# A gated attention and expert layer: the turn of the normalized rows half a step later, values ahead of the gate, and work of the first experts' weights moved

**Profile.** The page is one execution under the profiler, slowest core; times in us unless marked ns, Lnnn a source line. Parts: engine busy times, 40 slices in busy tenths (PEclk is TensorE's granted clock), DMA queues, the critical chain, the costliest instruction groups (busy, mean ns, idle before and its releaser), DMA issues.

```text
span 349.2 us, 9528 instructions
## 1 busy us (share of the span) xinstructions
PE 321.7 (92%) x3364; PEld 300.7 (86%) x3364; DVE 260.8 (75%) x706; ACT 195.6 (56%) x369; POOL 139.7 (40%) x181
## 2 busy tenths in 40 slices
PE   6599998999899967999999999999999999999980
PEld 6467776767679967999999999999999999999980
DVE  2666898987798953568988798888788888975560
ACT  1798888778877250663465346535643563366330
POOL 2433378755767872131233124312332233033302
PEclk9699999999999996999999999999999999999996
DMA  6999743164239245175295293572348233223212
GB/s 174 318 298 314 234 158 104 64 224 157 93 98 318 89 95 116 20 220 146 30 256 132 70 267 61 135 229 30 62 101 261 30 62 76 43 33 61 48 15 30
DMA packets 35309, 46.03 MB, mean 132 GB/s; under 512 B 3151, under 2 KB 31055, under 8 KB 35151
## 3 DMA queue, kind: packets, MB, share of 16 engines
q1 hardware_dynamic: 24456, 30.57, 29.3%
q0 software_dynamic: 7088, 9.51, 15.0%
q10 hardware_dynamic: 3735, 5.55, 5.0%
HBM read 29.49 MB, written 16.13 MB: 131 GB/s over the span
## 4 chain that ended last, share of the span: by engine, by line
PE 68%; DVE 12%; ACT 8%; issue 4%; DMA 3%; POOL 2%; SPq 0%; DVEq 0%; POOLq 0%; ACTq 0%
PE bank L1141 28%; PE bank L1155 19%; PE bank L1162 10%; PE bank L982 4%; ACT probs L511 4%; ACT probs L501 3%; PE bank L1057 2%; PE bank L1007 2%; DVE bn L597 2%; PE bank L1025 1%; DMA x_all<-x 1%; PE bank L1045 1%; PE bank L1034 1%; DVE x_all L649 1%; DVE q_t L630 1%
## 5 line engine op out<-in xcount | busy, mean ns | idle before, releaser
L569 ACT ACTIVATE hid_parts<-bank,b_in_now 128x256 fp32r<-128x256 f32 x152 | 66.4, 509 | 113.9 <-PE bank L1141 113.9
L453 POOL DMA_INDIRECT out<-y_sb,dest_i x38 | 64.2, 1691 | 152.3 <-DVE y_sb L897 146.5
L1141 PE MATMUL bank<-xs_t,w_in_sb 128*128 128x256 f32 x912 | 111.9, 281 | 0.0
L1141 PEld LDWEIGHTS bank<-xs_t,w_in_sb 128*128 128x128 f32 x912 | 109.4, 188 | 0.0
L1155 PE MATMUL bank<-w_out_sb,hid_parts 128*128 128x256 f32 x608 | 80.4, 285 | 0.0
L1155 PEld LDWEIGHTS bank<-w_out_sb,hid_parts 128*128 128x128 f32 x608 | 75.4, 190 | 0.0
L881 DVE TENSOR_TENSOR hid_parts<-hid,hid_parts 128x512 fp32r<-128x512 f32 x76 | 50.8, 687 | 27.3 <-ACT hid L569 27.3
L569 ACT ACTIVATE hid<-bank,b_in_now 128x256 f32<-128x256 f32 x152 | 67.1, 522 | 0.0
L1162 PE MATMUL bank<-w_out_sb,hid_parts 128*128 128x256 f32 x304 | 43.6, 287 | 0.0
L1162 PEld LDWEIGHTS bank<-w_out_sb,hid_parts 128*128 128x128 f32 x304 | 40.0, 194 | 0.1
L375 POOL DMA_INDIRECT slot_rows<-pay,slot_i x32 | 36.0, 1126 | 9.7 <-issue 6.3
(11 more groups left out here) (127 smaller groups left out, 365.7 us busy)
## 6 DMA issues: line engine op xcount, KB each, us to landing
w_in_raw<-w_in SPq DMA_DIRECT2D x6, 1024.0 KB, 5.9
w_out_raw<-w_out SPq DMA_DIRECT2D x6, 1024.0 KB, 9.8
xs<-slot_rows SPq DMA_DIRECT2D x20, 260.0 KB
slot_rows<-pad SPq DMA_DIRECT2D x17, 260.0 KB, 3.3
w_in_raw<-w_in ACTq DMA_DIRECT2D x2, 1024.0 KB, 7.4
out<-x_all SPq DMA_DIRECT2D x8, 256.0 KB, 4.9
w_out_raw<-w_out ACTq DMA_DIRECT2D x2, 1024.0 KB, 7.5
keys_raw<-keys_dram SPq DMA_DIRECT2D x8, 240.0 KB, 10.2
```

The costliest lines, as they stand in the source:

```text
L453: pool.indirect_dma_start(out=out, out_offset=bass.IndirectOffsetOnAxis(ap=dest_i[:, s:s + 1], axis=0), in_=y_sb[:, s, :], in_offset=None, ...
L569: ins = act.activation(out[:, 2 * m + k, :], HB[m][:, k * SLOT:(k + 1) * SLOT], ACT.Gelu, bias=b_in_now[i][:, 2 * m + k:2 * m + k + 1])
L1141: ins = pe.matmul(HB[m // 2][:, (m % 2) * SLOT:(m % 2 + 1) * SLOT], w_in_sb[i][:, w_part, c, m * P:(m + 1) * P], xs_t[:, x_part, c, :], st ...
```

**Old kernel.**

| what | value |
|---|---|
| time, median of 3 runs | 352.07 us (350.81 to 352.09) |
| the profiled execution | 351.17 us, span 349.2 us |
| TensorE busy | 321.7 us (92% of the span) |
| VectorE busy | 260.8 us (75%) |
| ScalarE busy | 195.6 us (56%) |
| GpSimd busy | 139.7 us (40%) |
| mean granted TensorE clock | 0.971 of full speed |

**Task.**

```python
x = x + tanh(g_xattn) * xattn(layernorm(x), ctx, ctx, mask, W_out, scale, log_C)
x = x + tanh(g_ffn) * ffn(layernorm(x), W_gate, W_in, b_in, W_out, b_out)

def xattn(query, key, value, mask, W_out, scale, log_C):   # 8 x 256 queries, 120 keys, 16 heads of 16
    u = einsum('hbqd,hbkd->hbqk', q, k) * scale / sqrt(16)
    logits = where(mask, -inf, tanh(u) * exp(log_C))
    return einsum('hbqk,hbkd->hbqd', softmax(logits), v) @ W_out.T   # heads joined first

def ffn(x, W_gate, W_in, b_in, W_out, b_out):              # 2048 rows of 256, 8 experts, top 2, hidden 1024
    top_w, top_idx = top_k(x @ W_gate, 2)
    top_w = softmax(top_w)
    for e in range(8):
        h = gelu(x @ W_in[e] + b_in[e])
        out += combine[..., e] * (h @ W_out[e] + b_out[e])
    return out
```

**Change tried.** The turn of batch b's rows for the gate moves from the end of step b+1 to step b+2, behind the second half of the scores, and ScalarE's copy of it moves behind the first exp. TensorE does the first half of the values ahead of the gate, of the query turn and of the projection, and in that half the weighted values come ahead of the head sums. VectorE's statistics and normalization of later batches move, one of them a step later. The four subtractions that make the low parts of expert 0's weights go from VectorE (steps 5 to 7) to GpSimd (steps 4 to 7). ScalarE's cast of expert 1's first weights moves ahead of the last copy of values. VectorE's subtractions of expert 1's second weights move behind the output rows of tile 0, and the bias times the row weights is computed ahead of the output rows, in all tiles. SP reads its counts from the plan before it waits for the sends. In the second tile the turn of the third tile's slots comes behind the low rows instead of ahead of them. No computation is added or taken away.

```diff
--- before.py
+++ after.py
@@ -292,12 +292,16 @@
             sp.dma_start(w_out_raw[0][:, :, :], w_out_view[2]).then_inc(w_out_in[0], 16)
             sp.wait_ge(plan_done, 1)
             end_with_pad(sp, 0, pad_out)
-            for i in range(PAYS):
-                sp.wait_ge(sent[i], sent_by(i, B))
-
-            def load_slots(e):
+
+            def all_sent():
+                for i in range(PAYS):
+                    sp.wait_ge(sent[i], sent_by(i, B))
+
+            def load_slots(e, filled=None):
                 first = sp.value_load(plan[0:1, bass.ds(e, 1)], min_val=0, max_val=MAXT)
                 count = sp.value_load(plan[0:1, bass.ds(e + 3 * E, 1)], min_val=1, max_val=NB)
+                if filled is not None:
+                    filled()
                 with sp.Fori(0, count) as t:
                     sp.wait_ge(pad_out, e * 16 + 16)
                     sp.wait_ge(xs_free, first + t + 1)
@@ -310,14 +314,14 @@
                 sp.dma_start(w_in_raw[i][:, :, :], w_in_view[e + 2]).then_inc(w_in_in[i], 16)
                 sp.dma_start(w_out_raw[i][:, :, :], w_out_view[e + 2]).then_inc(w_out_in[i], 16)
 
-            def slots_then(e, i, weights=True, more=True):
-                first = load_slots(e)
+            def slots_then(e, i, weights=True, more=True, filled=None):
+                first = load_slots(e, filled)
                 if more:
                     end_with_pad(sp, e + 1, pad_out)
                 if weights:
                     next_weights(e, i, first)
 
-            slots_then(0, 0, weights=False)
+            slots_then(0, 0, weights=False, filled=all_sent)
             load_slots(1)
             end_with_pad(sp, 2, pad_out)
             sp.wait_ge(next_low, 2 * DC)
@@ -381,15 +385,32 @@
                         if choose_next and k == 0 and s == ST - 1:
                             choice(b + 1)
 
+            def first_low(piece):
+
+                c = piece % 2
+                if piece < 2:
+                    pool.wait_ge(w_in_high, 1)
+                    raw, high, low = w_in_raw[0][:, c, :], w_in_sb[0][:, 0, c, :], w_in_sb[0][:, 1, c, :]
+                else:
+                    pool.wait_ge(w_out_high, 1)
+                    half = slice(c * HP, (c + 1) * HP)
+                    raw, high, low = (w_out_raw[0][:, half, :], w_out_sb[0][:, 0, half, :],
+                                      w_out_sb[0][:, 1, half, :])
+                ins = pool.tensor_tensor(low, raw, high, ALU.subtract)
+                if piece == 3:
+                    ins.then_inc(w_split, 1)
+
             def step(b):
                 if 0 <= b - 2:
                     choice(b - 2)
+                if 4 <= b < B:
+                    first_low(b - 4)
                 if 0 <= b - 1 < B:
                     rstd(b - 1, mv2, ve2, mv2_done, ve2_done, rstd2, rstd2_done)
                 if 0 <= b - 2:
-                    send(b - 2, b + 3 if b + 3 < B else None)
-                elif b + 3 < B:
-                    rstd(b + 3, mv1, ve1, mv1_done, ve1_done, rstd1, rstd1_done)
+                    send(b - 2, b + 2 if b + 2 < B else None)
+                elif b + 2 < B:
+                    rstd(b + 2, mv1, ve1, mv1_done, ve1_done, rstd1, rstd1_done)
 
             rstd(0, mv1, ve1, mv1_done, ve1_done, rstd1, rstd1_done)
             rstd(1, mv1, ve1, mv1_done, ve1_done, rstd1, rstd1_done)
@@ -401,7 +422,6 @@
                     pool.affine_select(out=part, in_=part, compare_op=ALU.not_equal, fill=1.0,
                                        base=-(c * PH * ST + s), pattern=[[-ROWS, RG], [-ST, PH], [0, DH]],
                                        channel_multiplier=1).then_inc(sel_done, 1)
-            rstd(2, mv1, ve1, mv1_done, ve1_done, rstd1, rstd1_done)
             step(0)
 
             pool.memset(ones[:, :], 1.0).then_inc(pool_step, 1)
@@ -519,20 +539,20 @@
                                ).then_inc(xn2_t_done, 1)
 
             def step(b):
-                if b < B:
-                    bounded(b, 0)
-                if 0 <= b - 2 < B:
+                bounded(b, 0)
+                if 0 <= b - 1:
+                    keep_values(b - 1)
+                weigh(b, 0)
+                if 0 <= b - 2:
                     xn2_turned(b - 2)
-                if 0 <= b - 1 < B - 1:
-                    keep_values(b - 1)
-                if b < B:
-                    weigh(b, 0)
-                    bounded(b, 1)
+                bounded(b, 1)
                 if b + 1 < B:
                     queries(b + 1)
-                if b < B:
-                    weigh(b, 1)
+                weigh(b, 1)
                 if b == B - 1:
+                    act.wait_ge(av_done, 2 * (B - 1))
+                    act.wait_ge(w_in_in[1], 16)
+                    act.activation(w_in_sb[1][:, 0, :, :], w_in_raw[1][:, :, :], ACT.Copy).then_inc(next_high, 1)
                     keep_values(b)
 
             act.dma_start(wo_sb[:, :, :], wo_t.rearrange("(c p) f -> p c f", p=P)).then_inc(wo_in, 16)
@@ -553,12 +573,9 @@
             for b in range(6, B):
                 step(b)
 
-            act.wait_ge(av_done, 2 * B)
-            act.wait_ge(w_in_in[1], 16)
-            act.activation(w_in_sb[1][:, 0, :, :], w_in_raw[1][:, :, :], ACT.Copy).then_inc(next_high, 1)
-            xn2_turned(B - 2)
             act.wait_ge(w_out_in[1], 16)
             act.activation(w_out_sb[1][:, 0, :, :], w_out_raw[1][:, :, :], ACT.Copy).then_inc(next_high, 1)
+            xn2_turned(B - 2)
             act.activation(warm[:, :], scal2[:, 0:1], ACT.Gelu)
 
             def gelus(i, t, pairs):
@@ -732,20 +749,10 @@
                 if b == 4:
                     dve.wait_ge(w_out_in[0], 16)
                     dve.tensor_copy(w_out_sb[0][:, 0, :, :], w_out_raw[0][:, :, :]).then_inc(w_out_high, 1)
-                    dve.wait_ge(w_in_high, 1)
-                if b in (5, 6):
-                    c = b - 5
-                    dve.tensor_tensor(w_in_sb[0][:, 1, c, :], w_in_raw[0][:, c, :], w_in_sb[0][:, 0, c, :], ALU.subtract)
                 if b == 7:
                     dve.wait_ge(bias_in, 32)
                     for e in range(EARLY):
                         b_in_of(e, e)
-                    dve.wait_ge(w_out_high, 1)
-                    for c in range(2):
-                        half = slice(c * HP, (c + 1) * HP)
-                        ins = dve.tensor_tensor(w_out_sb[0][:, 1, half, :], w_out_raw[0][:, half, :],
-                                                w_out_sb[0][:, 0, half, :], ALU.subtract)
-                    ins.then_inc(w_split, 1)
 
             def half_of_w_in(i, c):
                 return [w[:, bass.ds(c, 1), :].squeeze(1) for w in (w_in_raw[i], w_in_sb[i][:, 0, :, :], w_in_sb[i][:, 1, :, :])]
@@ -789,11 +796,8 @@
             low_query(0)
             dve.wait_ge(x_in[1], 16)
             stats1(1)
-            norm1(1)
             dve.memset(tail[:, :, :], 0.0).then_inc(xs_free, 1)
             dve.memset(wgt[:, :], 0.0).then_inc(y_sb_done, 1)
-            dve.wait_ge(x_in[2], 16)
-            stats1(2)
 
             def step(b):
                 if 0 <= b - 1 < B:
@@ -802,10 +806,16 @@
                     split_keys(b + 1)
                 if 0 <= b - 1 < B:
                     attend(b - 1)
+                if b + 1 < B:
+                    norm1(b + 1)
+                if b + 2 < B:
+                    if b + 2 == 2:
+                        dve.wait_ge(x_in[2], 16)
+                    if b + 2 == 4:
+                        dve.wait_ge(x_in[3], 16)
+                    stats1(b + 2)
                 if 0 <= b - 2:
                     choose(b - 2)
-                if b + 2 < B:
-                    norm1(b + 2)
                 if b + 1 < B:
                     low_query(b + 1)
                 first_weights(b)
@@ -817,12 +827,9 @@
                     invert(b)
                 if 0 <= b - 1 < B:
                     norm2(b - 1)
-                if b + 3 < B:
-                    stats1(b + 3)
 
             step(0)
             dve.wait_ge(scal_done, 2)
-            dve.wait_ge(x_in[3], 16)
             step(1)
             dve.wait_ge(consts_done, 1)
             for b in range(2, B):
@@ -881,12 +888,16 @@
                 dve.tensor_tensor(hid_parts[:, 1, 2 * m:2 * m + 2, :], hid[:, 2 * m:2 * m + 2, :],
                                   hid_parts[:, 0, 2 * m:2 * m + 2, :], ALU.subtract).then_inc(hid_low, 1)
 
-            def rows_out(e, t, splits=False):
+            def weigh_bias(e, t):
                 dve.wait_ge(meta_step, 5 * t + 5)
+                if later(t, 1):
+                    dve.wait_ge(y_sb_done, t * SS + 1)
                 for s in range(SS):
                     ins = dve.tensor_scalar(b_wgt[:, s, :], b_out_sb[:, bass.ds(e, 1), :].squeeze(1),
                                             wgt[:, s:s + 1], None, ALU.mult)
                 ins.then_inc(b_wgt_done, 1)
+
+            def rows_out(t, splits=False):
```

(87 more changed lines are left out.)

**After the run.** Run time went up by 0.96%.

The changed kernel takes 354.41 us (median of 20 runs, 352.99 to 357.33) against 351.38 us before (20 runs, 350.16 to 352.19): the ratio is 1.0096, with a 95% interval of 1.0074 to 1.0117. It became 1% slower. The profiled executions have spans of 354.9 and 349.2 us.

The account below looks back on a forecast made before the run. It took the attention's 11.7 us chain of waits, with TensorE and VectorE nearly full, and the wait before the third tile as bounds; 2.4 + 2 + 4.6 + 1.5 = 10.5 us, from 352.07 to about 341.6 us, range 335 to 348.

Parts of the forecast that it names:

- 4.4 us of gain: Attention: 2.4 us for the new order over 6 steps, plus 2 us for the subtractions leaving VectorE.
- The closing part: Before the third tile: TensorE's 4.58 us wait for slots goes, 4.6 us, plus 1.5 us of slow clock behind it.
- the 2.4, 1 and 1 us: Third tile's wait: subtractions moved from the send 2.4 us, counts read early about 1, low rows ahead of the turn over 1.
- One reason: Closing part: a send took 3.56 us beside VectorE's weight subtractions, neighbours 1.06 and 1.24; moving these away frees 2.4 us.
- The later turn takes this loop off the path: Attention chain, queries through VectorE's subtraction, residual and rows' turn to ScalarE, 11.7 us a step: 0.4 us gained in each of 6.
- this push of the query turn: Attention steps: values ahead of the gate push gate, query turn and projection toward the next scores; 0.4 us a step still counted.
- They should fit: Attention: GpSimd, busy 9.4 of 14 us, takes the four subtractions from VectorE, busy 13.1 of 14; 2 us gained.
- The adverse case of the prediction: Attention: query turn and inverse deviations held up, 1.5 us in each of 7 steps; 6.1 us still won; about 356 us.

**Why the prediction was wrong.**

The prediction was 341.6 us, faster by about 10 us; the time came out at 354.41 us, slower by 3.0 us. The main cause is that the new attention order and the move of four weight subtractions to GpSimd cost 10.7 us, where 4.4 us of gain had been counted: with the closing part of the change alone on the old attention the kernel took 343.71 us, and with the whole change 354.41 us. The loss is not one of each step. It comes in three single places, and undoing those three brought 8.8 us back (345.66 us).

1. **The closing part** (the wait for the third expert tile's slots goes, and the slow clock behind it with it) was counted at 6.1 us. This was right: alone it brought 7.3 us. The wait of 4.58 us fell to 0.17 us: the sends ended 2.9 us earlier, SP's early reading of the counts gave 0.7 us, and the low rows filled 0.95 us, near the 2.4, 1 and 1 us that the prediction gave them. That leaves 2.9 us of the 7.3 us for the slow clock and the rest, where 1.5 us had been counted. One reason was only half right: the last send still ran beside VectorE's pair of weight subtractions and took 1.83 us there, not 3.56 us. What made the send so long in the kernel before is not settled.

2. **"The later turn takes this loop off the path"**, counted at 0.4 us a step. The failed step is this gain of 2.4 us; it did not appear. The loop did go: ScalarE's waits for the turned rows (xn_t) fell from 5.6 us in seven steps to 0.9 us in one. But a step still takes 11.7 us. ScalarE's longest waits in the attention, first of the kernel before (what waited, for whom, us in total, times, longest):

```profile
ACT probs L501 <- PE bank L1007: 9.4, 7, 1.9
ACT xn_t L518 <- PE bank L982: 5.6, 7, 1.3
ACT q_t L486 <- PE bank L982: 4.0, 1, 4.0
```

and of the changed kernel:

```profile
ACT q_t L506 <- PE bank L996: 14.5, 8, 4.0
ACT att_t L514 <- PE bank L1042: 10.2, 4, 4.4
ACT probs L521 <- PE bank L1021: 6.4, 7, 1.9
```

   The wait moved to the turned queries (q_t), which now stand behind the first values and the gate on TensorE, and to the weighted values (att_t; 3.9 us of its 10.2 us lie in the one step of item 4). The chain that sets the step goes through the first values, the gate, the choice, the projection, the residual and the next inverse sums, 11.71 us a turn. The prediction named this push of the query turn and still left a gain; it should have added up the new order's loop from the rows, as it did for the old one. With the three bad places (items 3 to 5) undone, the new order reached batch 6 at 79.75 us, and the old order at 79.80 us.

3. **The start, which the prediction left out.** It judged the new order by a full step only. In step 0 there is no gate and no earlier batch: TensorE has nothing to do but wait for the first exp, and the query turn used to fill that wait. With the values ahead of it the next scores came 3.1 us later, and batch 1's first exp 5.3 us later. With only that order put back the kernel took 350.74 us, 3.7 us less.

4. **"They should fit" on GpSimd**, a gain of 2 us counted for the four subtractions. This step failed too. They fit by busy time, but busy time was the wrong measure. The first one ran beside VectorE's cast of the second weights and the cast took 3.91 us instead of 1.22 us; that step took 15.8 us instead of 11.7 us. With the four put back on VectorE the kernel took 352.53 us, 1.9 us less (barely clear of noise); with them left on GpSimd and only the first one made to wait for the cast, 351.49 us, 2.9 us less. The gain itself was small: 0.5 us over the next two steps, though VectorE's subtraction stood on the old chain with 1.13 us. The sign of this collision was in the trace before: a send took 3.56 us beside VectorE's large subtractions. The prediction read it as a cost of sends alone, and did not ask what a large operation on GpSimd does to one on VectorE beside it.

5. **The last step, left out as well.** With the values ahead of the gate, the projection waits for a choice that comes later, and the second values stand behind it: the stretch from batch 6's first exp to the last projection took 27.2 us instead of 23.0 us. Order and clock can be told apart by other traces. In the kernel with the start's query turn put back, and in the one with GpSimd's first subtraction held behind the cast, the last step had the new order too, but the projection ran at full clock (1.97 us instead of 3.47 us), and the stretch took 25.7 us in both. So about 2.7 us are the order and 1.5 us the half clock. Putting the old order back in this step alone brought 0.5 us by the medians, and shortened the stretch by 1.7 us in the trace, to 25.5 us with the half clock still there: it costs a new wait of 1.65 us where the two orders meet. With all three places undone the stretch took 24.6 us at full clock. For the last step and the clock together 8.8 - 3.7 - 1.9 = 3.2 us of the 8.8 us are left; the run times alone do not split them, and the full clock that the last projection had in the two traces named first may be part of their 3.7 and 2.9 us too.

The adverse case of the prediction (356 us: values and the work behind them hold up the query turn, GpSimd holds back the normalization, and the closing gain only partly makes up) was close in its total, 10.5 us of loss, but at 1.5 us in each of seven steps. That the totals agree is chance. The runs show the opposite shape: next to nothing in the steps between, and whole microseconds where an order meets a special case.

On the collision the Trainium skill ("SBUF — State Buffer", section "SBUF: two separate sides") says that VectorE and GpSimd share a pair of SBUF ports, which a GpSimd instruction, or a VectorE instruction in a two-port mode or with two SBUF inputs, takes for its whole length, and that the other engine is blocked meanwhile. The trace agrees with the block: the cast ended 1.10 us after GpSimd's subtraction, and takes 1.22 us by itself. The page also says that whichever starts first gets the pair. The starts of the trace's rows don't bear that out as they stand: in the kernel before, GpSimd's power had its row from 61.00 us and the cast from 61.34 us, and it was the power that took 1.59 us instead of 0.73 us. By the rows it can't be told at which moment an engine asks for the pair.

**What to carry to other kernels.**

An order for a pipeline's full step must be checked at its first and last steps too, where the work that covered a wait is missing; keep the old order there if it fills the wait. When a loop is taken off the critical path, add up the next loop from the rows before counting a gain. Before large elementwise work moves to GpSimd, look at what VectorE runs beside it: free busy time is not enough, and a single wait that keeps the two apart can be worth more than the move.

**What the runs showed of the hardware.**

A VectorE cast of 128x2048 elements took 1.22 us alone and 3.91 to 3.92 us beside a GpSimd subtraction of 128x1024 elements (2.35 us), in the three traces in which they met; the subtraction itself was not slowed (2.35 against 2.38 us apart). The reverse was seen too, with the same cast: a GpSimd operation of two elements per partition took 1.47 to 1.60 us instead of 0.73 us. A send that GpSimd began 0.15 us behind a pair of VectorE subtractions of 128x1024 elements took 3.56 us in the kernel before, and one that it began 0.22 to 0.23 us behind the same pair took 1.83 us in each of the other seven traces; no run shows what makes the difference. Other VectorE work beside GpSimd's later subtractions kept its time: the residual took 0.75 us at 96.83 us, while one of them ran.

The half clock in the last step came and went: behind the same 0.85 us of idle TensorE the projection took 3.3 to 3.5 us in three of the traces (granted clock 0.50 from 107 to 110 us in the changed kernel) and 1.97 us at a granted clock of 1.00 in the five others, the kernel before among them. The Trainium skill ("TensorE: Matmul & The Clock Gate", section "What's actually happening") has two levels of the clock, 1.2 and 2.4 GHz, set by how busy TensorE has been; the trace agrees with the two levels, 0.50 and 1.00 of full speed, but no run here shows what decides between them, and this stays open. It may be part of why the changed kernel's runs spread over 4.3 us, against 2.0 us before: a lower granted clock goes with a longer time, with a median of 356.1 us in the eight runs at 0.962 to 0.968 and of 353.6 us in the twelve at 0.971 to 0.980.
